# A searched schedule under new sums: VectorE's SBUF-only steps behind GpSimd's running sum

### What does this kernel compute?

```python
def step(h, inp):
    dt_t, B_t, C_t, u_t = inp
    dA = jnp.exp(dt_t[..., None] * A)
    h = h * dA + (dt_t * u_t)[..., None] * B_t[:, None, :]
    y = jnp.einsum('bds,bs->bd', h, C_t)
    return (h, y)
...
for e in range(E):
    w_tok = mult1 * (idx[:, 0] == e) + mult2 * (idx[:, 1] == e)
    h = jax.nn.silu(x @ w1[e].T) * (x @ w3[e].T)
    out = out + w_tok[:, None] * (h @ w2[e].T)
...
x = x + 0.5 * _L0_ffn_ref(_layernorm(x, axis=-1), L0_ffn_gate_w, L0_ffn_w1, L0_ffn_w2, L0_ffn_w3)
x = x + _L0_attn_ref(_layernorm(x, axis=-1), L0_attn_in_proj_w, L0_attn_conv_w, L0_attn_conv_b, L0_attn_x_proj_w, L0_attn_dt_proj_w, L0_attn_dt_proj_b, L0_attn_A_log, L0_attn_D, L0_attn_out_proj_w)
x = x + 0.5 * _L0_ffn_ref(_layernorm(x, axis=-1), L0_ffn_gate_w, L0_ffn_w1, L0_ffn_w2, L0_ffn_w3)
```

### What was edited?

The numbers of `AHEAD` are all new. Costs of small steps in `steps()` are changed (stats, rstd, choose, place, weigh, combine). In `plan()` a VectorE step marked `alone` (it touches SBUF only) ended later by a share of the overlap with GpSimd's last `alone` step (`SLOWED`), and such a GpSimd step stretched the VectorE step under way; now the VectorE step ends no earlier than its own cost after the GpSimd step ends, and nothing is stretched the other way. A VectorE step that comes after a VectorE step is offered 0.1 us later instead of 0.03 us. `open_to`, which says whether a step may take the shared PSUM bank, no longer looks through steps that free it. No instruction, tile or semaphore is changed, only the order of the steps on each engine.

```diff
-SLOWED = 0.55
...
-    ('x_in', 1): -3, ('x_in', 2): 10, ('x_in', 3): 31, ('late_in',): 1, ('zero_in',): -32, ('w2_in',): -268,
...
+    ('x_in', 1): 8, ('x_in', 2): -27, ('late_in',): -7, ('w2_in',): -1, ('load_w',): 31, ('split_hi',): -352,
...
-        op("DVE", 0.45 * nt, ("stats",) + key, *source)
-        op("POOL", 2.0, ("rstd",) + key, ("stats",) + key, alone=True)
+        op("DVE", 0.34 * nt, ("stats",) + key, *source)
+        op("POOL", 1.5, ("rstd",) + key, ("stats",) + key, alone=True)
...
-            op("DVE", 0.3, ("choose", n, part), ("score", n, PARTS[n] - 1) if part == 0 else ("choose", n, part - 1),
+            op("DVE", 0.15, ("choose", n, part), ("score", n, PARTS[n] - 1) if part == 0 else ("choose", n, part - 1),
...
-            op("DVE", 0.25, ("place", n, part), ("rank", n) if part == 0 else ("place", n, part - 1),
+            op("DVE", 0.22, ("place", n, part), ("rank", n) if part == 0 else ("place", n, part - 1),
...
-            op("DVE", 0.2, ("weigh", n, part), ("gate_exp", n) if part == 1 else ("weigh", n, part - 1), alone=True)
+            op("DVE", 0.15, ("weigh", n, part), ("gate_exp", n) if part == 1 else ("weigh", n, part - 1), alone=True)
...
-                op("DVE", 1.2, ("combine", n, part, c), *(("gather", n, k) for k in range((2 * part + c) * TILES, (2 * part + c + 1) * TILES)),
+                op("DVE", 1.3, ("combine", n, part, c), *(("gather", n, k) for k in range((2 * part + c) * TILES, (2 * part + c + 1) * TILES)),
...
-    def beside(start, us, until):
-
-        return start + us / SLOWED if us <= (until - start) * SLOWED else start + us + (until - start) * (1 - SLOWED) if until > start else start + us
-
     def offer(s):
-        at[s] = max((end[a] + (HOP if ops[a][0] != ops[s][0] else 0.03 - ops[a][3]) for a in ops[s][2]), default=0.0)
+        at[s] = max((end[a] + (HOP if ops[a][0] != ops[s][0] or ops[s][0] == "DVE" else 0.03 - ops[a][3]) for a in ops[s][2]), default=0.0)
         can[ops[s][0]].append(s)
 
     def open_to(last, s):
 
-        return all(a in end or a == s or (level[a] < level[s] and open_to(a, s)) for a in ops[last][2])
+        return all(a in end or a == s or (not ops[a][6] and level[a] < level[s] and open_to(a, s)) for a in ops[last][2])
...
         if alone and e == "DVE":
-            stop = beside(start, us, port["POOL"])
-        if alone and e == "POOL" and port["DVE"] > start:
-            longer = beside(start, port["DVE"] - start, stop) - port["DVE"]
-            clock["DVE"] += longer
-            port["DVE"] += longer
+            stop = max(stop, port["POOL"] + us)
```

More of the change, by code:

```diff
@@ L140 @@
-    ('drive', 3): -200, ('decay', 3): -240, ('scan', 3): -149, ('C', 3): -364, ('read', 3): -156, ('y_add', 3): 118,
-    ('out_proj', 3): -35, ('out_add', 3): -2,
+    ('x_in', 1): 8, ('x_in', 2): -27, ('late_in',): -7, ('w2_in',): -1, ('load_w',): 31, ('split_hi',): -352,
+    ('split_lo',): 6, ('a_exp',): -147, ('a_neg',): -273, ('conv_w',): -60, ('reset',): 71, ('stats', 'ffn', 0): 205,
+    ('norm', 'ffn', 0): 240, ('turn', 0): -2, ('xT', 0): -16, ('gate', 0): 167, ('score', 0): -7, ('choose', 0): 5,
@@ new lines @@
+    ('rank', 0): -42, ('place', 0): -27, ('regs', 0): -201, ('scatter', 0): 267, ('weigh', 0): 5,
+    ('gate_exp', 0): 308, ('load_x', 0): 336, ('turn_x', 0): 255, ('x_hi', 0): 482, ('x_lo', 0): 26, ('up_a', 0): 151,
+    ('up_b', 0): 262, ('act', 0): 61, ('h', 0): 14, ('turn_h', 0): 251, ('hT', 0): 238, ('down', 0): 250,
+    ('evac', 0): 202, ('store', 0): -69, ('gather', 0): -111, ('combine', 0): 76, ('stats', 'ffn', 1): -3,
+    ('rstd', 'ffn', 1): -6, ('nmr', 'ffn', 1): 259, ('norm', 'ffn', 1): 258, ('turn', 1): 225, ('xT', 1): 49,
@@ new lines @@
+    ('gate', 1): 63, ('score', 1): 40, ('choose', 1): -27, ('rank', 1): -1, ('regs', 1): 12, ('scatter', 1): -164,
+    ('weigh', 1): 102, ('gate_exp', 1): 54, ('load_x', 1): 88, ('turn_x', 1): 85, ('x_lo', 1): 123, ('up_a', 1): 16,
+    ('up_b', 1): 27, ('act', 1): -38, ('h', 1): -25, ('turn_h', 1): 16, ('hT', 1): 5, ('down', 1): 13, ('evac', 1): 2,
+    ('gather', 1): 8, ('combine', 1): 122, ('stats', 'ffn', 2): -74, ('rstd', 'ffn', 2): -47, ('norm', 'ffn', 2): 3,
+    ('turn', 2): 126, ('gate', 2): 67, ('score', 2): 31, ('choose', 2): 189, ('rank', 2): 52, ('regs', 2): -131,
@@ new lines @@
+    ('scatter', 2): -188, ('weigh', 2): 75, ('gate_exp', 2): 14, ('load_x', 2): -43, ('turn_x', 2): 50,
+    ('x_hi', 2): -19, ('x_lo', 2): -6, ('up_a', 2): -332, ('up_b', 2): -56, ('act', 2): 8, ('h', 2): 84,
+    ('turn_h', 2): -400, ('hT', 2): -38, ('down', 2): -553, ('evac', 2): -268, ('store', 2): 190, ('gather', 2): 70,
+    ('combine', 2): 11, ('stats', 'ffn', 3): 69, ('rstd', 'ffn', 3): 59, ('nmr', 'ffn', 3): -279,
+    ('norm', 'ffn', 3): -148, ('turn', 3): 55, ('xT', 3): 47, ('gate', 3): -63, ('score', 3): -56, ('choose', 3): 19,
@@ new lines @@
+    ('rank', 3): 94, ('place', 3): 22, ('regs', 3): -240, ('scatter', 3): 493, ('weigh', 3): -889, ('gate_exp', 3): 7,
+    ('load_x', 3): 7, ('turn_x', 3): 447, ('x_hi', 3): 49, ('x_lo', 3): -268, ('up_a', 3): 678, ('up_b', 3): 243,
+    ('act', 3): -12, ('h', 3): 327, ('turn_h', 3): 272, ('hT', 3): -199, ('down', 3): 272, ('evac', 3): -143,
+    ('combine', 3): -246, ('out', 0): 151, ('out', 1): 268, ('stats', 'ffn', 4): -157, ('rstd', 'ffn', 4): 77,
+    ('nmr', 'ffn', 4): -170, ('norm', 'ffn', 4): -59, ('turn', 4): 6, ('xT', 4): 557, ('gate', 4): 212,
@@ new lines @@
+    ('score', 4): 355, ('choose', 4): -157, ('rank', 4): 15, ('place', 4): -8, ('scatter', 4): -15,
+    ('weigh', 4): -151, ('gate_exp', 4): 2, ('load_x', 4): -153, ('turn_x', 4): -23, ('x_hi', 4): 6,
+    ('x_lo', 4): -150, ('up_a', 4): -720, ('act', 4): -51, ('h', 4): -199, ('turn_h', 4): -24, ('hT', 4): 10,
+    ('down', 4): -215, ('evac', 4): -29, ('store', 4): 306, ('gather', 4): 44, ('combine', 4): 13, ('out', 2): 395,
+    ('stats', 'ffn', 5): 166, ('rstd', 'ffn', 5): 33, ('nmr', 'ffn', 5): 97, ('turn', 5): 5, ('xT', 5): 493,
@@ new lines @@
+    ('gate', 5): -13, ('score', 5): 389, ('rank', 5): 27, ('place', 5): 52, ('regs', 5): 75, ('scatter', 5): -325,
+    ('weigh', 5): 285, ('gate_exp', 5): -16, ('load_x', 5): -164, ('turn_x', 5): 9, ('x_hi', 5): -68,
+    ('x_lo', 5): -57, ('up_a', 5): -143, ('up_b', 5): -115, ('act', 5): -448, ('h', 5): 51, ('turn_h', 5): -8,
+    ('hT', 5): 64, ('down', 5): -115, ('evac', 5): -98, ('store', 5): -174, ('gather', 5): 89, ('combine', 5): 351,
+    ('out', 3): -195, ('stats', 'mid', 0): -60, ('rstd', 'mid', 0): -68, ('nmr', 'mid', 0): -210,
@@ new lines @@
+    ('norm', 'mid', 0): 250, ('turn_mid', 0): 63, ('xm', 0): 392, ('conv', 0): 9, ('u', 0): 6, ('x_dbl', 0): 28,
+    ('dt_low', 0): -28, ('bc_hi', 0): 7, ('bc_lo', 0): 249, ('bc', 0): -34, ('dt_proj', 0): 402, ('dt_z', 0): 545,
+    ('sp_exp', 0): -1, ('sp_ln', 0): -1, ('sp_one', 0): 23, ('sp_mask', 0): -111, ('sp_rest', 0): 242,
+    ('sp_dt', 0): -104, ('dtu', 0): 1, ('in_proj', 0): -198, ('z', 0): 377, ('B', 0): 124, ('drive', 0): -5,
+    ('decay', 0): -46, ('scan', 0): -33, ('C', 0): -22, ('read', 0): -669, ('gate_y', 0): -171, ('out_proj', 0): -88,
@@ new lines @@
+    ('out_add', 0): -169, ('rstd', 'mid', 1): 29, ('nmr', 'mid', 1): -31, ('norm', 'mid', 1): 20,
+    ('turn_mid', 1): 409, ('xm', 1): 50, ('x_dbl', 1): -938, ('dt_low', 1): -27, ('bc_hi', 1): 259, ('bc_lo', 1): 3,
+    ('bc', 1): 179, ('dt_proj', 1): -99, ('dt_z', 1): 252, ('sp_exp', 1): -3, ('sp_ln', 1): -29, ('sp_one', 1): 23,
+    ('sp_mask', 1): 55, ('sp_rest', 1): 144, ('sp_dt', 1): -282, ('dtu', 1): -733, ('y_begin', 1): 115,
+    ('in_proj', 1): -85, ('z', 1): -109, ('B', 1): -103, ('drive', 1): -23, ('decay', 1): -258, ('scan', 1): -230,
@@ new lines @@
+    ('C', 1): -333, ('read', 1): -22, ('y_add', 1): 83, ('gate_y', 1): -300, ('out_proj', 1): -95,
+    ('out_add', 1): -113, ('stats', 'mid', 2): -136, ('rstd', 'mid', 2): 209, ('norm', 'mid', 2): -68,
+    ('turn_mid', 2): -32, ('xm', 2): 27, ('conv', 2): -80, ('u', 2): -197, ('x_dbl', 2): 193, ('bc_hi', 2): -663,
+    ('bc_lo', 2): -6, ('bc', 2): -136, ('dt_proj', 2): 252, ('dt_z', 2): 258, ('sp_ln', 2): 269, ('sp_one', 2): -140,
+    ('sp_mask', 2): 979, ('sp_rest', 2): 582, ('sp_dt', 2): 33, ('dtu', 2): -200, ('y_begin', 2): -79,
@@ new lines @@
+    ('in_proj', 2): -131, ('z', 2): 181, ('B', 2): 428, ('drive', 2): -10, ('decay', 2): 127, ('scan', 2): -472,
+    ('C', 2): -110, ('read', 2): -169, ('y_add', 2): 473, ('gate_y', 2): 151, ('out_proj', 2): -45,
+    ('out_add', 2): 159, ('rstd', 'mid', 3): -11, ('nmr', 'mid', 3): -313, ('norm', 'mid', 3): 67,
+    ('turn_mid', 3): -244, ('xm', 3): -185, ('conv', 3): -93, ('u', 3): 132, ('x_dbl', 3): -550, ('dt_low', 3): -7,
+    ('bc_lo', 3): 95, ('bc', 3): 11, ('dt_proj', 3): 57, ('dt_z', 3): 1, ('sp_exp', 3): -2, ('sp_ln', 3): 92,
@@ L142 @@
+    ('sp_one', 3): -176, ('sp_mask', 3): 29, ('sp_rest', 3): 286, ('sp_dt', 3): 84, ('y_begin', 3): 132,
```

(2 more changed lines are left out.)

### What does the profiler show before the change?

One profiled execution on the slowest core, in us unless ns is written; L12 is line 12 of the kernel. 1 busy time (PEld: TensorE's weight loads), 2 busy tenths in 40 slices (PEclk: granted clock), 3 DMA queues, 4 the chain that ended last, 5 costly groups with the idle time before them and its releaser, 6 DMA issues. The chain is left out here.

```text
span 697.5 us, 8921 instructions
## 1 busy us (share of the span) xinstructions
PE 487.8 (70%) x2468; PEld 340.6 (49%) x2468; DVE 515.5 (74%) x791; ACT 428.0 (61%) x627; POOL 305.8 (44%) x226
## 2 busy tenths in 40 slices
PE   1069898956878988842553674167987889979990
PEld 1058786544656556620211341034666567767870
DVE  4725237169997889999999879999998999643311
ACT  4245646397876879875356645549886884443540
POOL 1513033613372424358833526863437447643004
PEclk9999999888998999975675766559999999999995
DMA  8921121110110000001000000120001111213101
GB/s 316 374 61 39 54 72 39 50 46 16 32 56 28 16 16 16 16 19 29 25 0 0 0 1 23 34 64 16 27 15 43 50 42 35 76 60 101 54 16 57
DMA packets 41021, 35.50 MB, mean 51 GB/s; under 512 B 3976, under 2 KB 35984, under 8 KB 40976
## 3 DMA queue, kind: packets, MB, share of 16 engines
q1 hardware_dynamic: 36880, 26.54, 11.8%
q0 software_dynamic: 4096, 8.40, 4.2%
HBM read 19.72 MB, written 15.20 MB: 50 GB/s over the span
## 5 line engine op out<-in xcount | busy, mean ns | idle before, releaser
L721 POOL TENSOR_TENSOR y<-y,prod 128x1024 f32<-128x1024 f32 x64 | 151.5, 2367 | 175.1 <-DVE prod L1291 151.6
L1282 DVE TENSOR_TENSOR_SCAN state<-decay,drive 128x1024 f32<-128x1024 f32 x64 | 146.2, 2284 | 8.8 <-DVE drive L1268 7.2
L1214 DVE TENSOR_TENSOR h<-act,ps_b 128x512 f32<-128x512 f32 x106 | 72.1, 680 | 98.5 <-PE ps_b L936 68.8
L970 PE MATMUL ps_d<-w_sb,hT 128*128 x848 | 117.9, 283 | 12.5 <-ACT hT L790 11.4
L970 PEld LDWEIGHTS ps_d<-w_sb,hT 128*128 128x128 f32 x848 | 109.6, 195 | 29.5 <-issue 24.7
L870 ACT ACTIVATE decay<-dt,a_neg 128x512 f32<-128x512 f32 (+1 forms) x128 | 86.0, 714 | 33.7 <-DVE state L1282 32.8
L705 POOL DMA_INDIRECT y_got<-y_slots,slot x64 | 62.5, 977 | 93.3 <-DMA y_slots<-y_sorted 76.8
L790 ACT ACTIVATE hT<-ps_t 128x512 f32<-128x512 f32 x106 | 63.1, 595 | 65.1 <-PE ps_t L958 56.0
L693 POOL DMA_INDIRECT x_slots<-normed,slot x64 | 65.6, 1025 | 74.0 <-DVE slot L1173 57.4
L784 ACT ACTIVATE act<-ps_a 128x512 f32<-128x512 f32 x106 | 63.3, 597 | 35.0 <-DVE h L1214 18.1
L1268 DVE TENSOR_TENSOR drive<-dtu,drive 128x1024 f32<-128x1024 f32 x64 | 78.2, 1222 | 4.2 <-PE drive L1014 4.0
(11 more groups left out here) (128 smaller groups left out, 779.0 us busy)
## 6 DMA issues: line engine op xcount, KB each, us to landing
x_sorted<-x_slots SPq DMA_DIRECT2D x22, 256.0 KB, 2.7
y_slots<-y_sorted SPq DMA_DIRECT2D x22, 256.0 KB, 2.2
decay<-w SPq DMA_DIRECT2D x8, 512.0 KB, 7.6
x_slots<-y_got SPq DMA_DIRECT2D x4, 512.0 KB, 8.8
w_sb<-w SPq DMA_DIRECT2D x8, 256.0 KB, 8.6
x_sorted<-x_slots SPq DMA_DIRECT2D x6, 192.0 KB, 2.5
y_slots<-y_sorted SPq DMA_DIRECT2D x6, 192.0 KB, 2.0
res<-x SPq DMA_DIRECT2D x4, 256.0 KB, 10.4
```

Source lines behind the costliest of these rows:

```text
L721: nc.gpsimd.tensor_tensor(y[:, :, :], y[:, :, :], prod[:, n % 2], ALU.add).then_inc(y_added, 1)
L970: last = nc.tensor.matmul(tile(ps_d, j), hT[:, f * 128:(f + 1) * 128], w2_sb[:, bass.ds(e, 1), f, :], start=(f == 0), stop=(f == FC - 1))
L1214: TT(h[:, q % 2, :], act[:, :], ps_b[:, :], ALU.mult).then_inc(h_done, 1)
L1282: nc.vector.tensor_tensor_scan(state_sb[:, :, :].rearrange("p i l -> p (i l)"), decay[:, n % RING_A, :], drive[:, :, :].rearrange("p i l - ...
```

### What were the times without the change?

| what | value |
|---|---|
| median of three runs | 699.26 us (694.6 to 699.54) |
| the profiled execution, its time and its span | 699.67 us, 697.5 us |
| VectorE (DVE) busy | 515.5 us, 74% |
| TensorE (PE) busy, mean granted clock | 487.8 us, 70%, 0.872 |
| ScalarE (ACT) busy | 428.0 us, 61% |
| GpSimd (POOL) busy, of that the running sum `y` | 305.8 us, of that 151.5 us in 64 of 2.37 us |
| scans on VectorE | 64 of 2.28 us, the first starts at 156.7 us, the last at 585.7 us |
| combine `res<-y_got,share,res` on VectorE, 64 | 319 ns least, 344 ns median, 2965 ns most |
| `nmr` of 8 columns, of 4 columns (mean) | 1228 ns x2, 380 ns x8 |
| `bc` cast at rows 32 to 63, at rows 64 to 95 (mean) | 892 ns x4, 418 ns x4 |

### What did the forecast say?

VectorE was taken to bound the kernel between 200 and 590 us, TensorE and its round trips to carry the expert blocks before and after. 699 - 4.5 (stretched steps) - 4 (first scan or tail) = 690.5 us; predicted 691, range 678 to 705 us.

### Did it help?

Run time went down by 1.1%.

| | before | after |
|---|---|---|
| time, median (all runs of this comparison) | 698.31 us (694.6 to 699.54, 4 runs) | 690.19 us (687.85 to 690.56, 4 runs) |
| ratio to before | 1 | 0.9885, 95% interval 0.984 to 0.9931 |
| span of the profiled execution | 697.5 us | 688.4 us |
| VectorE busy | 515.5 us | 513.8 us |

The change is faster, 8.1 us by the medians. The later comparisons ran the kernel before again, 25 times in one of them: 697.99 us median, 694.05 to 700.64. Its times go with TensorE's clock: the six fastest of the 25 (695.07 us at most) had a mean granted clock of 0.879 to 0.882, the other nineteen (696.97 us at least) 0.868 to 0.877.

A forecast was written before the change was run, and what follows sets the result against it.

The forecast's parts named there:

- the two terms that the forecast took off: Half of the stretched time, 4.5 us in the sum, and an earlier first scan or shorter tail, 4 us, off 699 us.
- VectorE sets the pace between 200 and 590 us: Middle of the kernel: VectorE bounds it, busy 127.06 of 140 us in the stretch from 200 us; not before or after.
- Half of the stretched time comes back, 4 to 5 us: VectorE's combines, keep, bc cast and nmr lose about 13 us, some 9 where VectorE is full; half of that returns.
- The first scan starts earlier, or the tail is shorter, 4 us: Search with truer costs uses VectorE's 58 idle us before 200 us, or shortens the tail; 4 us for both.

### Why was the prediction right in its number and wrong in its reason?

- **The number.** 691 us was forecast, with a chance of 0.5 for over 1% faster; 690.19 us was measured, ratio 0.9885. A second comparison of the new order gave 689.19 us, ratio 0.988. Neither of the two terms that the forecast took off came about as said, so that it met the number is luck.
- **"VectorE sets the pace between 200 and 590 us": right in the main.** The change moved the last scan from 585.7 to 576.4 us and left the tail behind it at 112 us (111.8 before). It doesn't hold everywhere: with the new front alone VectorE had 2.45 us less to do from the fifth to the ninth scan, and the stretch took the same 27.8 us.
- **"Half of the stretched time comes back, 4 to 5 us": this step failed.** "Stretched" is what a VectorE step takes longer beside GpSimd's sum. For an nmr step the rule is what the trace shows: started 0.07 us behind the sum, it took 2.30 us and ended with it. But between the first and the last scan the stretched time, put at some 9 us, was 12.2 us before and 12.3 us after. It went from the bc cast, nmr and the gates to the combines, whose four instructions can be held up in the middle, and to one step of the softplus (2.57 us in place of 0.42). With the sum cut to one column the new order was still 5.7 us shorter between the scans. In the tail the old order paid for a stretched combine that the new one doesn't have: 1.4 us. By the medians the lead of the new order shrank from 8.1 to 2.8 us with the short sum; what else went into that, the falls of the clock below among it, wasn't separated.
- **"The first scan starts earlier, or the tail is shorter, 4 us": right in size, wrong in place.** The first scan's 3.2 us were a fall of TensorE's clock in one execution of the old order. Three other executions with the same old instructions up to there started their first scan at 153.4 to 153.9 us, and five with the new ones at 153.4 to 154.7 us. The tail stayed at 112 us.
- **The main cause: the order of the steps between the scans, and that it fits its front.** With the new order at both ends and the old one between, the kernel takes 695.36 us (694.11 to 696.21); with the whole new order, on the same chip, 689.19 us (688.18 to 689.58). So the order between the scans is worth 6.2 us of the 8 to 10 us by which the new order leads the old. By the profiles, 2.2 to 3.3 us of it lie between the scans at an equal count of VectorE instructions: the waits of a scan right behind its drive are 20 in place of 34, of 0.2 us each, of which other waits take back 1.2 us, and the stretched time was less in one of two profiles. Another 2.0 to 2.6 us lie in the tail, where the layer's closing add comes 1.8 us sooner behind the last scan: with the old order between the scans it waited 1.62 us for TensorE's product in place of 0.22, and the gate ahead of it stood 0.5 us later.
- **The rest of the lead, 2 to 4 us, is open.** The new front alone (the steps up to the fourth scan) took 695.73 us beside 697.99 (ratio 0.9943 to 0.9995). It gets 3.4 us of VectorE's expert work done ahead of the fifth scan, but the stretch that the work was taken from, at a granted clock of 0.75 beside 1.00, is no shorter. The kernel before takes 694.05 to 700.64 us, and its fast executions are those with the higher mean clock (0.879 to 0.882); the new order takes 687.85 to 690.56 us, at 0.867 to 0.877. In the first profile of the kernel before, stretches at a lower granted clock took longer by 3.2 us ahead of the first scan, 1.6 to 2.1 us behind the ninth and 1.2 us behind the 53rd, than the same VectorE work took in other executions. So a part of the lead may be that the new order loses less to such falls; no run tests that.
- **The parts don't add.** The new rest on the old front took 701.15 us, 0.6% slower than the kernel before, since the first four scans then took 34.5 us in place of 22.8. Seven gate steps moved behind the last scan, alone, gained about 1.2 us between the scans and cost 2.4 us in the tail, and the time didn't change (1.0011, 0.9987 to 1.0035). The old table under the new sums took 735.93 us.
- **What the sums did.** In their arithmetic the old sums put the new order 2.7 us behind the old one, the new sums 13.9 us ahead. So the changed sums let the search find this order, though the stretched time that they promised to save (13.4 down to 6.5 us) was hardly saved (15.7 down to 13.6 us by the traces). Whether a search as long without the rule on GpSimd's sum would have found an order as good wasn't tried on the chip and stays open.

The Trainium skill, "SBUF — State Buffer", section "SBUF: two separate sides", calls the port pair of VectorE and GpSimd an exclusive lock that goes to whichever starts first, for its whole instruction. The nmr step agrees: 2.30 us beside the sum's 2.34 us. The combine of 4.02 us agrees in that one instruction was held until a sum of 2.35 us was over, but not in who started first: by the records that instruction started 0.66 us ahead of the sum. A gather's issue ran on GpSimd at that moment; whether it had part in the hold isn't shown.

### What carries over to other kernels?

A rule of contention in a scheduler's sums has to hold for each instruction, in both directions: a step of four instructions can be held up in the middle, also by a GpSimd step that is recorded as starting a little later. Judge a searched order by the stretches between events that both orders have (first scan, last scan, end), not by one part transplanted into the old order, since a rest without its front can be slower than both. Before a difference of 1 to 3 us between two profiles is given to the change, look at the same stretch in a third execution with the same instructions, and at the clock granted in it.

### What did the hardware show that was not expected?

- The same instructions behind the same 3.23 us wait of TensorE got the lower level of the clock (0.50) in one execution and the upper one in another, and the eight matmuls that followed took 6.45 us and 3.67 us. TensorE's timeline of the kernel before, then of the old order with the short sum:

```profile
120.68 6.45 PE L987 MATMUL scratch<-xm,conv_w 128*128 128x512 f32 x8 [3.23 <-issue]
```

```profile
120.50 3.67 PE L987 MATMUL scratch<-xm,conv_w 128*128 128x512 f32 x8 [3.23 <-issue]
```

- A VectorE instruction that started ahead of the sum can be held up by it. In the kernel before, one instruction of a combine started at 202.48 us, 0.43 us ahead of a sum, and took 2.97 us; in the kernel after, one took 3.17 us with a start 0.66 us ahead. Both began while GpSimd issued a gather.
- Not every step on SBUF only is held up by GpSimd's sum. In the kernel after, a reduce and a reciprocal ran inside one at their usual durations:

```profile
581.09 2.40 POOL L711 TENSOR_TENSOR y<-y,prod 128x1024 f32<-128x1024 f32 x1
581.23 0.29 DVE L1189 TENSOR_REDUCE share<-gap 128x16 f32<-128x128 f32 x1
...
582.03 0.24 DVE L1191 RECIPROCAL share<-share 128x16 f32<-128x16 f32 x1
```

The new sums hold both up. The same section of the Trainium skill's "SBUF — State Buffer" says that VectorE takes the lock for an operation with two SBUF inputs or in a two-port mode, which these two rows don't contradict: each has one input. In which mode they ran no row here shows.
- A scan right behind the drive that it needs started 0.20 us after that one's end (573.45 to 573.65 us in the kernel before), while a product that needs nothing of its neighbour started 0.08 us ahead of that one's end (582.92 and 582.84 us).
